# Stencil neighbours as two extra output chunks of the layer product, and head-token sums by block transposes and one matmul, in an eight-core Trainium2 kernel

**Profile.** One profiled execution on the slowest core, in us unless ns is written; L12 is line 12 of the kernel. 1 busy time (PEld: TensorE's weight loads), 2 busy tenths in 40 slices (PEclk: granted clock), 3 DMA queues, 4 the chain that ended last, 5 costly groups with the idle time before them and its releaser, 6 DMA issues.

```text
span 457.7 us, 5088 instructions; the slowest of 8 cores (451.0 to 457.7 us)
## 1 busy us (share of the span) xinstructions
PE 413.6 (90%) x2038; PEld 349.7 (76%) x2038; DVE 300.9 (66%) x434; ACT 150.3 (33%) x212; POOL 92.9 (20%) x70
## 2 busy tenths in 40 slices
PE   5967999766889629999999999999999999999997
PEld 4745788666889629888888888888888888888886
DVE  3799939999359656873737363676463644964757
ACT  2554461440666601423131233223130514040400
POOL 1624536568306660000000000000000000200000
PEclk9896899986779958999999999999999999999999
DMA  7990202003100000432222222242222222252002
GB/s 135 283 328 22 80 14 92 1 1 112 72 1 1 15 24 8 139 137 95 89 92 95 92 92 93 92 185 92 93 92 92 93 92 93 71 205 93 0 1 92
DMA packets 8799, 40.03 MB, mean 87 GB/s; under 512 B 1226, under 2 KB 2118, under 8 KB 4680
## 3 DMA queue, kind: packets, MB, share of 16 engines
q1 hardware_dynamic: 7448, 30.27, 19.8%
q0 software_dynamic: 1328, 9.44, 5.9%
HBM read 38.13 MB, written 1.05 MB: 86 GB/s over the span
## 4 chain that ended last, share of the span: by engine, by line
PE 69%; DVE 17%; DMA 6%; ACT 3%; SPq 2%; issue 1%; POOL 1%; DVEq 0%; ACTq 0%
PE psum L153 22%; PE psum L154 21%; PE psum L155 21%; DMA temporal<-x 4%; PE psum L1573 3%; DMA raw<-in_wg 2%; DVE x_prefix L1052 2%; DVE trace L1052 2%; DVE x_prefix L1038 2%; DVE trace L1038 1%; DVE trace L1062 1%; DVE soma L881 1%; SPq L433 1%; POOL w_lo L711 1%; DVE ctx_edge L908 1%
## 5 line engine op out<-in xcount | busy, mean ns | idle before, releaser
L153 PE MATMUL psum<-a_hi,w_hi 128*128 128x512 f32 (+4 forms) x572 | 215.8, 377 | 34.9 <-DVE a_lo L1163 13.2
L154 PE MATMUL psum<-a_lo,w_hi 128*128 128x512 f32 (+4 forms) x572 | 213.1, 373 | 0.0
L155 PE MATMUL psum<-a_hi,w_lo 128*128 128x512 f32 (+4 forms) x572 | 212.3, 371 | 0.0
L153 PEld LDWEIGHTS psum<-a_hi,w_hi 128*128 128x128 f32 x572 | 113.8, 199 | 54.9 <-POOL w_lo L711 13.0
L155 PEld LDWEIGHTS psum<-a_hi,w_lo 128*128 128x128 f32 x572 | 113.7, 199 | 17.8
L154 PEld LDWEIGHTS psum<-a_lo,w_hi 128*128 128x128 f32 x572 | 113.9, 199 | 17.1
L1192 DVE SCALAR_TENSOR_TENSOR a_lo<-psum,a_hi 128x512 fp32r<-128x512 f32 x48 | 32.8, 689 | 79.2 <-ACT a_hi L690 79.2
L690 ACT ACTIVATE a_hi<-psum 128x512 fp32r<-128x512 f32 x48 | 28.4, 598 | 145.8 <-PE psum L155 145.8
L485 ACT ACTIVATE w_hi<-raw 128x2048 fp32r<-128x2048 f32 x27 | 51.5, 1909 | 14.5 <-DMA raw<-in_swi 7.0
L1197 DVE TENSOR_TENSOR w_lo<-raw,w_hi 128x2048 fp32r<-128x2048 f32 x21 | 47.9, 2282 | 0.0
L728 POOL DMA_INDIRECT raw<-in_wi,row_at x4 | 3.8, 948 | 179.1 <-DVE x_prefix L1206 179.1
(11 more groups left out here) (203 smaller groups left out, 374.2 us busy)
## 6 DMA issues: line engine op xcount, KB each, us to landing
raw<-in_swi SPq DMA_DIRECT2D x8, 1024.0 KB, 4.8
raw<-in_swo SPq DMA_DIRECT2D x8, 1024.0 KB, 4.7
raw<-in_g SPq DMA_DIRECT2D x3, 1024.0 KB, 4.8
x_prefix<-in_xp SPq DMA_DIRECT2D x4, 256.0 KB, 8.5
raw<-in_wg SPq DMA_DIRECT2D x4, 256.0 KB, 8.6
raw<-in_wg SPq DMA_DIRECT2D x1, 1024.0 KB, 12.6
x<-in_xo SPq DMA_DIRECT2D x1, 1024.0 KB, 14.9
trace<-in_xt SPq DMA_DIRECT2D x1, 1024.0 KB, 13.9
```

The source lines that it names most:

```text
L153: pe.matmul(out, w_hi, x_hi, start=start, stop=False)
L154: pe.matmul(out, w_hi, x_lo, start=False, stop=False)
L155: return pe.matmul(out, w_lo, x_hi, start=False, stop=stop)
```

**Old kernel.**

| what | value |
|---|---|
| time, median of 3 runs | 458.4 us (458.32 to 461.33) |
| profiled execution: span of its slowest core (6) | 457.7 us |
| spans of all cores | 451.0 to 457.7 us |
| busy: PE, DVE, ACT, POOL | 413.6, 300.9, 150.3, 92.9 us |
| DVE busy in the window 200 to 400 us (PE busy all 200 us) | 113.9 us |
| granted clock, 155 to 170, 170 to 175, 175 to 184, 200 to 400 us | 0.70, 0.53, 1.00, 1.00 |
| PE waits for DVE a_lo (L1163), stencil | 13.2 us in 2, longest 12.8 |

**Computes.**

```python
x = x + _L0(x, ...)                      # gated traces, soma, layer norm
# _L1: a layer whose weights are picked per batch element
y = einsum('bnh,boh->bno', x, weight[subject_id]) + bias[subject_id]
x = x + y
# _L2: a 5-point stencil over tokens (y) and features (x), reflecting edges
lap_x = yp_x[:, :, :-2] - 2.0 * y + yp_x[:, :, 2:]
lap_y = yp_y[:, :-2, :] - 2.0 * y + yp_y[:, 2:, :]
x = x + zX * lap_x + zY * lap_y + zR * y * (1.0 - y)
# _L3: three MLPs; the gate reads token 0 of each MLP's output
s0 = relu(x @ swi[0]) @ swo[0];  s1 = relu(x @ swi[1]) @ swo[1]
eo = relu(x @ wi[type_label]) @ wo[type_label]
w = softmax(relu(concat(eo[:, 0], s0[:, 0], s1[:, 0]) @ g1) @ g2)
x = x + eo * w[0] + s0 * w[1] + s1 * w[2]
```

**Change tried.** Stencil: the weights of two more output chunks are made ahead of time, each the sum of the two feature columns beside an output of chunk 0 or 3 (`side_weights`, with the residual's identity already in), scaled by zX and split into high and low. After each token half of L1, TensorE multiplies the same input by them (`sides`), and VectorE adds the result from PSUM with a bias (`add_features`). The eight DMAs and the two VectorE additions for chunks 0 and 3 go. The weights and biases are made in `side_weights`, `side_biases`, one ScalarE activation and one more VectorE pass; GpSimd gathers two more bias tiles.

Head token: VectorE transposes each 128 x 512 tile in blocks of 32 x 32 and reduces it to 128 x 16 (`fold`); one fp32 matmul of 16 columns with a constant mask sums the partitions, and VectorE picks its own band of the result with two small instructions. The order of VectorE's work in the last unit and the place of two sums in TensorE's order change too.

```diff
...
@@ -124,16 +126,22 @@
 MEAN_BANK = (6, 7)
 
 INNER, OUTER = 0, 1
+SIDES = 2
 CHUNKS = (slice(1, K - 1), slice(0, K, K - 1))
 CHUNKS_OF = ((1, 2), (0, K - 1))
 
 LATE = 2
 L1_ORDER = CHUNKS_OF[INNER] + CHUNKS_OF[OUTER]
-W1_BANK = (dict(zip(L1_ORDER, (6, 3, 1, 4))), dict(zip(L1_ORDER, (2, 7, 0, 5))))
-HIDDEN_BANK = (6, 3, 1)
-Y_BANK = (4, 2, 0, 5)
-HEAD_BANK = 7
+W1_BANK = (dict(zip(L1_ORDER, (6, 3, 1, 4))), dict(zip(L1_ORDER, (6, 3, 0, 5))))
+SIDE_BANK = ((2, 7), (1, 4))
+HIDDEN_BANK = (6, 3, 2)
+Y_BANK = (7, 1, 4, 0)
+HEAD_BANK = 5
 REST_BANK = HIDDEN_BANK[0:2]
+BANDS = P // SQUARE
+SUM_COLS = E // SQUARE
+SUM_SLOTS = 4
+GATE_AT, LOGITS_AT = SUM_SLOTS * SUM_COLS, (SUM_SLOTS + 1) * SUM_COLS
 OUT_HALF = (slice(0, NT // 2), slice(NT // 2, NT))
 
 
...
@@ -320,8 +337,8 @@
     SUM_AT = {what: n + 1 for n, what in enumerate(SUMS)}
 
     def sum_block(what):
-        at = K * (SUM_AT[what] % 4)
-        return psum[:, HEAD_BANK, at:at + K]
+        at = SUM_COLS * (SUM_AT[what] % SUM_SLOTS)
+        return psum[:, HEAD_BANK, at:at + SUM_COLS]
     HALVES_AT = {(h, j): h * K + j + 1 for h in range(2) for j in range(K)}
     ALL_HALVES = 2 * K
     OUT_PARTS = [(j, slice(0, NT)) for j in range(K - 1)] + [(K - 1, c) for c in OUT_HALF]
...
@@ -441,23 +460,7 @@
         for r in range(RAW_AT[SOMA], RAW_AT[wi_tile(0)]):
             load(r)
 
-        def load_shift(h):
-
-            c = HALF[h]
-            sp.wait_ge(x2_done, X2_AT[h, K - 2])
-            sp.dma_start(shift[0:1, 0, c], x[0:1, 1, c]).then_inc(shift_loaded[h][0], 16)
-            sp.dma_start(shift[P - 1:P, K - 1, c], x[P - 1:P, K - 2, c]).then_inc(shift_loaded[h][1], 16)
-            sp.wait_ge(x2_done, X2_AT[h, 0])
-            sp.dma_start(shift[0:P - 1, K - 1, c], x[1:P, 0, c]).then_inc(shift_loaded[h][1], 16)
-            sp.wait_ge(x2_done, X2_AT[h, K - 1])
-            sp.dma_start(shift[1:P, 0, c], x[0:P - 1, K - 1, c]).then_inc(shift_loaded[h][0], 16)
-
-
-        for r in range(RAW_AT[wi_tile(0)], RAW_AT[wi_tile(1)] + 1):
-            load(r)
-        for h in range(2):
-            load_shift(h)
-        for r in range(RAW_AT[wi_tile(1)] + 1, len(RAW)):
+        for r in range(RAW_AT[wi_tile(0)], len(RAW)):
             load(r)
         for n, (j, c) in enumerate(OUT_PARTS):
             sp.wait_ge(out_ready, n + 1)
@@ -612,6 +615,9 @@
         for j in range(K):
             mixed_part(1, j)
 
+        act.wait_ge(side_summed, 1)
+        act.activation(side_hi, side_raw, ACT.Identity, bias=no_bias[:, 0:1], scale=col("zx")).then_inc(side_hi_done, 1)
+
         def squares(j):
             act.wait_ge(out_group, GROUP_AT[0, j])
             act.activation(square[:, j, HALF[0]], block_of(OUT_BANK, 0, j), ACT.Square).then_inc(squared, 1)
...
@@ -1080,6 +1103,35 @@
         dve.wait_ge(t_hi_done, EX_AFTER_J)
         dve.tensor_tensor(t_lo[:, :, 0:EX], temporal[:, :, 0:EX], f(t_hi[:, :, 0:EX]), ALU.subtract).then_inc(t_lo_ex, 1)
 
+        def side_weights():
+
+            dve.wait_ge(residual_added, K)
+            left, right = side_raw[:, :, 0:P], side_raw[:, :, P:2 * P]
+            src = raw_of(W1)
+            dve.tensor_tensor(left[:, :, 1:P], src[:, :, P + 1:2 * P], src[:, :, 3 * P:4 * P - 1], ALU.add)
+            dve.tensor_tensor(right[:, :, 0:P - 1], src[:, :, 2 * P:3 * P - 1], src[:, :, 1:P], ALU.add)
+            dve.tensor_tensor(left[:, :, 0:1], src[:, :, P:P + 1], src[:, :, P:P + 1], ALU.add)
+            dve.tensor_tensor(right[:, :, P - 1:P], src[:, :, 3 * P - 1:3 * P], src[:, :, 3 * P - 1:3 * P], ALU.add)\
+               .then_inc(side_summed, 1)
+
+        def side_biases():
+
+            inner, outer = b1[:, 1:K - 1], b1_beside[:].rearrange("p s k -> p (s k)")[:, K - 1:K + 1]
+            edges = identity[:, 0:P:P - 1]
+            dve.wait_ge(b1_loaded, 16 * (1 + SIDES))
+            chain(dve.tensor_tensor(side_bias[:, :], inner, outer, ALU.subtract))
+            settled()
+            chain(dve.tensor_tensor(side_bias[:, :], side_bias[:, :], edges, ALU.mult))
+            settled()
+            chain(dve.tensor_tensor(side_bias[:, :], side_bias[:, :], outer, ALU.add))
+            settled()
+            chain(dve.tensor_tensor(side_bias[:, :], side_bias[:, :], inner, ALU.add))
+            settled()
+            chain(dve.tensor_scalar(side_bias[:, :], side_bias[:, :], col("zx"), None, ALU.mult))
+
+        side_weights()
+        side_biases()
+
 
         def mix(h, j):
             dve.wait_ge(gate_done, HALVES_AT[h, j])
@@ -1103,6 +1155,9 @@
         settled()
         dve.tensor_tensor(square[:, 0, HALF[0]], square[:, 0, HALF[0]], square[:, 1, HALF[0]], ALU.add).then_inc(squares_added, 1)
 
+        dve.wait_ge(side_hi_done, 1)
+        dve.scalar_tensor_tensor(out=side_lo, in0=side_raw, scalar=col("zx"), in1=f(side_hi), op0=ALU.mult, op1=ALU.subtract)\
+           .then_inc(side_lo_done, 1)
         n = wo_tile(0)
         wait_raw(dve, n)
         wait_slot_free(dve, n)
@@ -1130,20 +1185,20 @@
             dve.tensor_tensor(x1_lo[:, j, HALF[1]], x[:, j, HALF[1]], f(x1_hi[:, j, HALF[1]]), ALU.subtract).then_inc(x1_lo_late, 1)
 
 
-        def beside(p, i):
-
-            c = PART[p]
-            if i == OUTER:
-                for h in range(1 + p):
-                    for n in range(2):
-                        dve.wait_ge(shift_loaded[h][n], 32)
-                chain(dve.tensor_tensor(shift[:, CHUNKS[i], c], shift[:, CHUNKS[i], c], x[:, CHUNKS[INNER], c], ALU.add))
-            else:
-                chain(dve.tensor_tensor(shift[:, CHUNKS[i], c], x[:, 0:K - 2, c], x[:, 2:K, c], ALU.add))
+        def beside(p):
+
+            chain(dve.tensor_tensor(shift[:, CHUNKS[INNER], PART[p]], x[:, 0:K - 2, PART[p]], x[:, 2:K, PART[p]], ALU.add))
 
         def add_features(p, i):
             at = CHUNKS[i], PART[p]
             dve.wait_ge(lap_b, LAP_AT[p, i])
+            if i == OUTER:
+                dve.wait_ge(side_group, SIDES * (p + 1))
+                for n, k in enumerate(CHUNKS_OF[OUTER]):
+                    ins = dve.scalar_tensor_tensor(out=x3[:, k, PART[p]], in0=psum[:, SIDE_BANK[p][n], 0:PART_N[p]],
+                                                   scalar=side_bias[:, n:n + 1], in1=x3[:, k, PART[p]], op0=ALU.add, op1=ALU.add)
+                ins.then_inc(side_read, 1)
+                return
             settled()
             chain(dve.scalar_tensor_tensor(out=x3[:, at[0], at[1]], in0=shift[:, at[0], at[1]], scalar=col("zx"),
                                            in1=x3[:, at[0], at[1]], op0=ALU.mult, op1=ALU.add))
@@ -1152,7 +1207,10 @@
             at = CHUNKS[i], PART[p]
             if (p, i) != (0, INNER):
                 dve.wait_ge(lap_t, LAP_AT[p, i] - 1)
-            settled()
+            if i == OUTER:
+                dve.wait_ge(side_read, p + 1)
+            else:
+                settled()
             dve.scalar_tensor_tensor(out=x3[:, at[0], at[1]], in0=pairs[:, at[0], at[1]], scalar=col("zy"),
                                      in1=x3[:, at[0], at[1]], op0=ALU.mult, op1=ALU.add).then_inc(x3_done, 1)
 
@@ -1167,19 +1225,17 @@
         dve.wait_ge(x2_done, X2_AT[0, CHUNKS_OF[OUTER][1]])
 
         chain(dve.tensor_scalar(pairs[:, :, HEAD0:HEAD0 + 1], x[:, :, HEAD1:HEAD1 + 1], 2.0, None, ALU.mult))
-        beside(0, INNER)
+        beside(0)
         add_features(0, INNER)
         add_tokens(0, INNER)
-        beside(0, OUTER)
         x3_part(0, INNER)
         add_features(0, OUTER)
         add_tokens(0, OUTER)
         dve.wait_ge(x2_done, X2_AT[1, CHUNKS_OF[OUTER][1]])
-        beside(1, INNER)
+        beside(1)
         x3_part(0, OUTER)
         add_features(1, INNER)
         add_tokens(1, INNER)
-        beside(1, OUTER)
         x3_part(1, INNER)
         add_features(1, OUTER)
         add_tokens(1, OUTER)
@@ -1210,6 +1266,26 @@
                 else:
                     chain(ins)
 
+        def fold(rows, n):
+
+            chain(dve.transpose(turned, rows))
+            settled()
+            if n > 2:
+                dve.wait_ge(sum_done, n - 2)
+            dve.tensor_reduce(folded[:, n % 2, :], turned.rearrange("p (b c) -> p b c", c=SQUARE), AX_X, ALU.add)\
+               .then_inc(fold_done, 1)
+
+        def fold_in(u):
+            dve.wait_ge(head_in_done, u + 1)
+            fold(head_in[u % 2], SUM_AT["in", u])
+
+        def fold_out(m):
+            dve.wait_ge(head_out_done, (m + 1) * QUARTERS)
+            fold(head_out, SUM_AT["out", m])
+
+        def own_band(src):
+            return src.rearrange("p (k g) -> p k g", k=K), band[:, :].unsqueeze(1).to_broadcast([P, K, BANDS])
+
         def head_first(u, chunks):
 
             if chunks[0] == 0:
@@ -1222,8 +1298,11 @@
         def head_second(u):
             m, q = divmod(u, QUARTERS)
             dve.wait_ge(sum_done, SUM_AT["in", u])
-            dve.tensor_scalar(hid_h[:, :], sum_block(("in", u)), 0.0, None, ALU.max).then_inc(sum_read, 1)
```

(147 more changed lines are left out.)

2 lines of the change are left out of this document (added).

**Outcome.** Faster: a run takes 3.4% less time than it did.

The kernel after the change took 443.2 us (median of 4 runs, 442.1 to 444.7) against 458.9 us for the kernel before beside it. The ratio is 0.9656, with a 95% interval of 0.962 to 0.969: 15.7 us faster. The forecast was 441.0 us, between 436.5 and 447.5.

A forecast was written before the change was run, and what follows sets the result against it. TensorE was taken to bound the MLPs, and a chain from L1 through the shifting copies, VectorE and ScalarE the stencil. 458.4 - 9.4 - 9 + 1 = 441.0 us, 8 in 10 between 436.5 and 447.5.

The forecast's parts named there:

- 9.4 saved in the stencil: Stencil, L1 to second MLP unit: copies go, 48 matmuls come; 17.3 us against 27.7, less 1 us of waits.
- 9 on the head token: Head-token sums in the MLPs: 0.90 us each down to 0.3, sixteen save 9.6 us, taken as 9.
- 1 lost ahead of them: Before the layer norm ahead of the stencil: side weights' low part adds about 1.2 us on VectorE, costing 1 us.
- a wait in the last unit: MLPs: TensorE should not wait for the folds, except perhaps in the last unit; no separate size given.
- The danger that the prediction named: MLPs: folds make weights' low parts late, 1.7 us in each of 12 units, 20 us; 463 us total; chance of slower 0.03.
- the 1 us allowed for waits: Stencil: 1 us of TensorE waits allowed, turning 17.3 us against 27.7 into 9.4 us saved.
- some 0.7 us an instruction, should fit beside them: Stencil: remaining VectorE work, 0.7 us an instruction, fits beside added matmuls, so the unit's 96 matmuls follow directly, full clock.

**Why the prediction was right, and where its terms were off.**

The main cause of the 15.7 us lies in two places, each shown by a run that made it alone. Over the stretch from the layer L1 to the second MLP unit, TensorE no longer waits 12.8 us for copies to the neighbouring partition: that stretch fell from 39.4 to 32.1 us, by 7.4 us, also with the stencil part alone. Over the MLPs, the head token's sums take two TensorE instructions instead of eight: that stretch fell from 270.8 to 261.3 us, by 9.5 us, also with the head part alone. The two together are 16.9 us of TensorE's time. The whole runs show 15.7, with an interval from 14.2 to 17.4: the start of L1 differs by up to 10 us between cores and executions, and 0.3 us were lost ahead of it.

Of the three terms of the forecast, 9.4 saved in the stencil, 9 on the head token and 1 lost ahead of them, the stretches show 7.4, 9.5 and 0.3. The first was 2.0 us too good, the other two together 1.2 us too bad. That the sum came within 2.2 us of the measured time is in part this offset, and so in part luck.

**The head token.** The prediction took 0.90 us for an old sum and estimated 0.3 for a new one, 16 of them, 9 us in all after 0.6 us for waits. The new sum is 0.23 us, so 16 of them save 10.7 us; one wait of 1.0 us for the first fold takes from that, and 9.5 us were measured. That the count of instructions is the reason was shown by issuing the new matmul four times: the sum took 0.90 us again and the MLPs 10.7 us more. The folds' 22 us on VectorE cost TensorE nothing on most cores but that one wait. VectorE had 43% of its time free there, and the sums stand far behind the folds in TensorE's order, as the prediction said; it had thought of a wait in the last unit, and the one there is stands at the first sum. The danger that the prediction named, the folds making the weights late by 1.7 us in every unit, did not appear: no such wait is in TensorE's list.

**The stencil.** The prediction had 9.4 us and the traces 7.4. The mechanism is right: with the copies left out and nothing added the stretch fell to 33.1 us. With the copies kept and TensorE's clock held up by matmuls whose result nothing reads it stayed at 39.4 us on five cores and grew to 40.7 to 40.9 on three. So the copies are the cause and the clock is not. The term that was mis-sized is the 1 us allowed for waits between the first unit's matmuls: two waits, 2.06 and 0.86 us, are in the trace, 2.9 in all. The step that failed is "some 0.7 us an instruction, should fit beside them". In the second part a pair of subtractions took 5.68 us, because GpSimd was at work on a 128 x 2048 subtraction of 4.73 us. The first of the pair took 0.98 us; the second took 4.78 and ended at 171.6 us, GpSimd's instruction at 171.3. With that GpSimd instruction moved behind the stencil the pair took 1.31 us, both waits went, and the stretch fell by another 2.2 us to 29.9.

It was there to be read in the trace of the kernel before. In its timeline (core 6) a VectorE addition in the stencil took 3.62 us where its twin took 0.70. It ended at 168.6 us, just behind the GpSimd instruction beside it, which ended at 168.0:

```profile
164.94 3.62 DVE L1140 TENSOR_TENSOR temporal<-temporal,x 128x516 f32<-128x516 f32 x1 [8.63 <-DMA temporal<-x]
...
176.75 0.70 DVE L1140 TENSOR_TENSOR temporal<-temporal,x 128x516 f32<-128x516 f32 x1 [3.19 <-DMA temporal<-x]
```

```profile
163.52 4.49 POOL L711 TENSOR_TENSOR w_lo<-raw,w_hi 128x2048 fp32r<-128x2048 f32 x1
168.49 0.74 DVE L1163 TENSOR_TENSOR a_lo<-trace,a_hi 128x254 fp32r<-128x254 f32 x2
```

The subtraction that released TensorE stands right behind the long addition, so some 2.9 of the 12.8 us that TensorE waited were GpSimd's and not the copies'. There it was hidden: the stretch ended behind the second copies, whose addition began at 176.75 us, and TensorE waited for that part too. Once the copies were gone it was the next limit, and a forecast has to look for that.

The Trainium skill, "SBUF — State Buffer", section "Who interferes with whom", states that a VectorE instruction with two SBUF inputs contends with a GpSimd instruction that reads SBUF, and it calls the port pair that the two share an exclusive lock. This case agrees, by the 5.68 us against 1.31.

**Ahead of the stencil.** The prediction took off 1 us for the low part of the side weights, 1.28 us on VectorE before the layer norm. The distance from the start of the layer norm's last eight matmuls to L1's first grew from 1.97 to 2.30 us, so 0.3 us were lost there. Whether the other preparation costs anything stays open. In the four kernels that make the side weights L1 began at 141.5 us on average over all cores, in the four that do not at 140.5, but single cores spread by 2.2 us around these means.

**What stays open.** Whether the 2.2 us can be had: with the GpSimd instruction behind the stencil they were lost again, since it then held up the head token's multiply-adds (6.52 us for three, which take 2.33) and the first sum waited 2.9 us for its fold. A placement that harms neither was not tried. Why a wait of 2 to 3 us was followed by a lower clock on some cores and not on others is not shown either.

**What to carry to other kernels.**

When TensorE is full, count its small instructions: a reduction over partitions by one-column matmuls cost TensorE 0.90 us for four, and a block transpose and a reduction, 1.4 us on an engine with free time, brought that to 0.23. When TensorE waits for a copy between partitions, a product with prepared weights can replace it: 48 extra matmuls, 5.8 us of work, still left the stretch 7.4 us shorter, because the wait of 12.8 us that they removed was longer than they are. Before a forecast on a chain of VectorE instructions, lay GpSimd's timeline beside it and look for VectorE rows that take several times their usual duration, for they are hidden only as long as something else is slower.

**What the runs showed of the hardware.**

The first thing is how long a GpSimd instruction can hold up VectorE, however little VectorE has to do. In the kernel before, a VectorE addition of one element per partition took 4.57 us. It began while GpSimd was at work and ended with it, at 52.4 us (core 6):

```profile
47.85 4.57 DVE L967 TENSOR_TENSOR react<-small 128x1 f32<-128x1 f32 x1
```

```profile
47.30 5.10 POOL L711 TENSOR_TENSOR w_lo<-raw,w_hi 128x2048 fp32r<-128x2048 f32 x1 [2.44 <-ACT w_hi L485]
```

With an operand in PSUM that did not happen. With GpSimd at work from 66.41 for 4.61 us, three multiply-adds with one operand from PSUM took 2.07 us together, and the fourth, alike but with both from SBUF, 3.56 us, until half a microsecond behind GpSimd's end:

```profile
66.02 2.07 DVE L1038 SCALAR_TENSOR_TENSOR x_prefix<-psum,blend_w,gated 128x512 f32<-128x512 f32 x3 [7.08 <-POOL gated L734]
68.01 3.56 DVE L1038 SCALAR_TENSOR_TENSOR x_prefix<-misc,blend_w,gated 128x512 f32<-128x512 f32 x1
```

```profile
66.41 4.61 POOL L711 TENSOR_TENSOR w_lo<-raw,w_hi 128x2048 fp32r<-128x2048 f32 x1 [0.53 <-ACT w_hi L485]
```

The second thing is that an fp32 matmul of 16 columns cost TensorE's stream no more than one of a single column: four took 0.90 us in both cases, 0.23 us apiece. The price went with the number of instructions and not with the columns.

The third is that waits of the same length were not followed by the same clock. With GpSimd's weight preparation moved behind the stencil, TensorE waited 2.9 us for the first fold on all eight cores. In the 4.8 us behind it the granted clock was 1.00 on three cores, whose MLPs took 263.3 us, and 0.50 to 0.64 on the other five, whose MLPs took 264.8 to 266.7 us.
